# The product of C with the heads' decays, made by GpSimd instead of VectorE

## What was changed

`decayed_c` moves, with its waits and its semaphore, from VectorE's program to GpSimd's. There it stands behind the sums of squares of the unit before and ahead of the decay of the state. Buffers, loads and the other lists are as before.

```diff
@@ GpSimd
+            def decayed_c(g, u):
+
+                g, u = (g + 1, 0) if u == UNITS else (g, u)
+                c = u % C
+                if c:
+                    ge(pool, s_eb[u % 2], eb_landed(g, u).times(16))
+                    if c == 1:
+                        ge(pool, s_bc, At(g, 5, 5))
+                    pool.tensor_tensor(eb[:, u % 2], eb[:, u % 2], c_cur[:, c][:, None, :].to_broadcast([P, HH, P]),
+                                       ALU.mult).then_inc(s_cd, 1)
+
@@
                         y_lo(U - 1)
                         sum_squares(U - 1, (u - 1) % C)
+                    if not (is_last(g) and u == UNITS - 1):
+                        decayed_c(g, u + 1)
                     if 0 < u % C < C - 1:
                         decay_state(g, u)
                     for t in early_split(g, u):
@@ VectorE
-            def decayed_c(g, u):
-
-                g, u = (g + 1, 0) if u == UNITS else (g, u)
-                c = u % C
-                if c:
-                    ge(dve, s_eb[u % 2], eb_landed(g, u).times(16))
-                    if c == 1:
-                        ge(dve, s_bc, At(g, 5, 5))
-                    dve.tensor_tensor(eb[:, u % 2], eb[:, u % 2], c_cur[:, c][:, None, :].to_broadcast([P, HH, P]),
-                                      ALU.mult).then_inc(s_cd, 1)
-
@@
                         split_wo(g, u // C)
                     if not (is_last(g) and u == UNITS - 1):
-                        decayed_c(g, u + 1)
                         clamp(g, u + 1)
                     add_skip(g, u)
                     gate_of(g, u)
```

## What the kernel has to compute

```python
A_cumsum = jnp.cumsum(Ac, axis=-1)
M = Gm * jnp.transpose(Lmat, (0, 2, 3, 4, 1))
Y_diag = jnp.einsum('bclsh,bcshp->bclhp', M, xch)
states = new_states[:, :-1]
state_decay = jnp.transpose(jnp.exp(A_cumsum), (0, 2, 3, 1))
Y_off = jnp.einsum('bclhn,bchpn->bclhp', Cch, states) * state_decay[..., None]
y = (Y_diag + Y_off).reshape(Bz, L, H, P) + D_residual
var = jnp.mean(jnp.square(y), axis=-1, keepdims=True)
y = y * jax.lax.rsqrt(var + EPS) * norm_w
y = y * jax.nn.silu(gate)
return y @ out_proj_w.T
```

## The kernel as it stood

| | us |
|---|---|
| median of 3 runs | 2016.69 (2012.69 to 2017.7) |
| the profiled execution | 2018.17, span 2016.5 |
| TensorE (PE) busy | 1801.6 (89%) |
| VectorE (DVE) busy | 1403.7 (70%) |
| ScalarE (ACT) busy | 1172.9 (58%) |
| GpSimd (POOL) busy | 1204.1 (60%) |
| chain that ended last, by engine | PE 43%, DVE 20%, issue 10%, ACT 8%, DMA 4%, POOL 0% |
| of that chain, `eb` on VectorE (L1009) | 1% |
| TensorE waits for `x_tm` of VectorE (L972) | 61.6, in 53 waits |
| VectorE waits for the DMA into `eb` | 252.2, in 63 waits |

### One profiled run, no edit

How to read it: one execution, slowest core, us unless ns; L and a number is a source line. 1 busy time by engine, 2 the same in 40 slices (tenths; PEclk the granted TensorE clock), 3 DMA queues, 4 the chain that set the end, 5 groups by cost and what they waited for, 6 DMA issues and landing times.

```text
span 2016.5 us, 33077 instructions
## 1 busy us (share of the span) xinstructions
PE 1801.6 (89%) x10246; PEld 1350.9 (67%) x10372; DVE 1403.7 (70%) x1590; ACT 1172.9 (58%) x1528; POOL 1204.1 (60%) x1238
## 2 busy tenths in 40 slices
PE   6778989998988989899898989989898899989896
PEld 5556766676766767667665767667676676767664
DVE  7667776777667785677857767567766778586744
ACT  4456665666646666466655566656564666565542
POOL 5336764676646666466745766457654667557653
PEclk9899999999989999899998999989999999999988
DMA  3334443443434444444443444444443444435331
GB/s 117 97 113 152 146 136 119 150 148 127 145 113 130 134 137 126 123 150 138 133 124 116 154 135 129 125 134 148 139 132 113 146 137 139 131 126 175 123 128 63
DMA packets 214931, 264.78 MB, mean 131 GB/s; under 512 B 17377, under 2 KB 153697, under 8 KB 214724
## 3 DMA queue, kind: packets, MB, share of 16 engines
q1 hardware_dynamic: 214724, 262.28, 40.9%
HBM read 190.01 MB, written 72.22 MB: 130 GB/s over the span
## 4 chain that ended last, share of the span: by engine, by line
PE 43%; DVE 20%; issue 10%; ACT 8%; DMA 4%; SPq 1%; DVEq 1%; ACTq 0%; POOL 0%
PE pa L1220 25%; DVE cv L960 8%; PE p_out L1220 4%; DVE m_t L989 4%; PE p_y L1271 3%; PE p_st L1287 3%; PE p_y L1275 3%; PE p_xb L1244 2%; DMA sgx_d<-cv 2%; ACT L907 2%; DVE x_tm L972 2%; ACT xT L779 1%; DVE eb L1009 1%; ACT sg_out L760 1%; PE p_xb L1220 1%
## 5 line engine op out<-in xcount | busy, mean ns | idle before, releaser
L1220 PE MATMUL pa<-xn_hi,w_hi 128*128 128x512 f32 x1160 | 504.4, 435 | 32.0 <-issue 18.3
L1220 PE MATMUL pa<-xn_lo,w_hi 128*128 128x512 f32 x1160 | 470.7, 406 | 0.0
L1220 PE MATMUL pa<-xn_hi,w_lo 128*128 128x512 f32 x1160 | 469.8, 405 | 0.0
L960 DVE SCALAR_TENSOR_TENSOR cv<-raw,w_par,cv 128x1023 f32<-128x1023 f32 (+2 forms) x240 | 374.2, 1559 | 69.1 <-ACT cv L769 60.6
L649 POOL TENSOR_TENSOR yg_lo<-yg,yg_hi 128x512 fp32r<-128x512 f32 x128 | 186.9, 1460 | 274.6 <-ACT yg_hi L800 274.3
L1009 DVE TENSOR_TENSOR eb<-eb,c_cur 128x1024 f32<-128x1024 f32 x112 | 169.3, 1512 | 252.5 <-DMA eb<-e_d 252.2
L602 POOL TENSOR_TENSOR w_lo<-w_raw,w_hi 128x512 fp32r<-128x512 f32 x144 | 194.7, 1352 | 240.8 <-DVE cv L960 143.5
L1220 PEld LDWEIGHTS pa<-xn_hi,w_hi 128*128 128x128 f32 x1160 | 228.4, 197 | 83.4 <-issue 27.9
L625 POOL TENSOR_TENSOR xdt<-x_tm,tm 128x512 f32<-128x512 f32 x128 | 146.9, 1147 | 227.2 <-PE p_y L1275 117.7
L1220 PE MATMUL p_out<-wo_hi,yg_hi 128*128 128x512 f32 x512 | 237.1, 463 | 48.2 <-DVE wo_lo L1048 42.0
L754 ACT ACTIVATE raw<-pa 128x512 f32<-128x512 f32 x160 | 94.1, 594 | 307.7 <-PE pa L1220 307.7
(11 more groups left out here) (201 smaller groups left out, 3233.2 us busy)
## 6 DMA issues: line engine op xcount, KB each, us to landing
sgx_in<-sgx_d SPq DMA_DIRECT2D x128, 512.0 KB, 3.7
eb<-e_d SPq DMA_DIRECT2D x112, 512.0 KB, 4.6
w_raw<-w_in SPq DMA_DIRECT2D x145, 260.0 KB, 3.9
sgx_d<-sg_out SPq DMA_DIRECT2D x68, 512.0 KB, 3.8
sgx_d<-cv SPq DMA_DIRECT2D x60, 512.0 KB, 3.7
wo_raw<-w_out SPq DMA_DIRECT2D x16, 1032.0 KB, 8.2
acc<-hidden SPq DMA_DIRECT2D x4, 512.0 KB, 5.5
seg_r<-seg_d SPq DMA_DIRECT2D x128, 6.0 KB
```

Source lines behind the costliest of these rows:

```text
L960: dve.scalar_tensor_tensor(out=cv[:, j:L], in0=raw[:, 0:L - j], scalar=w_par[:, t.slot, 3 - j:4 - j], in1=cv[:, j:L], op0=ALU.mult, op1=AL ...
L1220: ins = pe.matmul(out, a, b, start=first and i == 0, stop=last and i == n - 1)
```

## On the chip

New time over old: 1.0167, so slower.

The changed kernel takes 2050.45 us (median of 4 runs, 2046.41 to 2051.26) against 2016.77 us before (4 runs): a ratio of 1.0167, 95% interval 1.0148 to 1.0186. It is slower by 33.7 us where some 27 us less was forecast.

What follows compares the result with a forecast made beforehand. The prediction took TensorE to bound the kernel, busy 89% of the span. Its terms, 29 + 8 - 10, gave some 27 us off 2016.77 us: 1990 us, range 1972 to 2014 us.

Steps and rivals of the forecast that it cites:

- TensorE bounds the kernel, and what can be won is mostly its waits: Whole kernel: TensorE busy 89% of the span; its waits for transposed x from PSUM are the largest steady item.
- GpSimd needs about 2.1 us for the product: In 112 of 128 units, the 128x1024 float32 product takes GpSimd about 2.1 us, against VectorE's median of 1.37 us.
- 29 us in the units that split the output weights: Two units per group: TensorE's 1.81 us wait before its second transposes all comes back, 16 units, 29 us.
- some 8 us elsewhere: Most other units gain nothing, as the add waits for p_y; a few gain about half a microsecond, perhaps 8 us together.
- 10 us taken off the gain for the taps that GpSimd's longer work stretches: VectorE's taps, 3.91 us undisturbed and 5.23 us beside GpSimd's work, lengthen as that work slides under them: about 10 us lost.
- No loss by the order: Where the load lands last, GpSimd waits, multiplies 2.1 us, decays 1.0 us; next state still about 3.6 us after landing: no gain.
- The way to the other side: GpSimd hands over split weights and decayed states too late, stretching taps half a microsecond in most units: 2035 us; slower 0.12.
- GpSimd's waits for the loads might hurt by themselves: Part of the 2035 us case: late loads hold GpSimd in order, so it hands over its work too late.

## Looking back

### Why the prediction was wrong

The main cause: on GpSimd the product reads SBUF beside VectorE's instructions with two SBUF inputs, and it stands ahead of the decay of the state and pushes back what follows it. By these two ways it costs 69 us, twice what VectorE's relief is worth. With the product left out, and only the wait for its load kept on GpSimd, the kernel took 1981.3 us, 0.983 of the kernel before; with it, 2050.5 us, 1.017 of it. With write-only memsets of about the same length, placed behind the decay, it took 1974.1 us, again 0.983 of the kernel before.

- **TensorE bounds the kernel, and what can be won is mostly its waits: right for this change.** It was busy 1801.6 us before and 1803.0 us after. Its waits grew from 20.5 to 24.3 us per group, about 30 us over eight groups, where the two profiled executions lie 28.2 us apart.
- **GpSimd needs about 2.1 us for the product: somewhat low.** The median in the changed kernel was 2.37 us. The Trainium skill, GPSIMD Engine Reference, section Elementwise — side-by-side cycle accounting, gives 4497 ns for a two-input float32 operation of 2048 elements; half of that, an estimate of 2.25 us, lies between the two.
- **Taking the product off VectorE gives back 29 us in the units that split the output weights and some 8 us elsewhere: nearly right by itself.** Without any product the kernel gained 34 us. In the changed kernel, too, TensorE's waits for x and B in those units fell from 3.8 to 0.6 us per group, 26 us over eight groups. But there the split ended later, and the wait for it grew from 6.0 to 9.0 us, which took nearly all of that back.
- **10 us taken off the gain for the taps that GpSimd's longer work stretches: the term that failed.** The direction was right and the size far too small. In the thirteenth unit VectorE's taps had an idle GpSimd beside them before, and the product's load lands just as they begin: they went from 3.92 to 6.60 us. The weights' split and the gate product, which also read two inputs from SBUF, weren't counted. In a group's second unit the split took 4.61 us after 3.71, and not beside the product: the decay and the low part of the weights, pushed back by it, now lay beside the split. Over the whole kernel VectorE was busy 1320.4 us with the product on GpSimd and 1253.7 us with the product left out, 67 us less for the same instructions. With the product put behind the decay, so that mainly this way was left, the kernel still took 2032.1 us, 51 us above the one without the product.
- **No loss by the order, since in the unit with the latest load the next state comes as late as before: wrong in going from that unit to the others.** In it the next state did come 3.9 us after the product could start, against a forecast of 3.6. In other units the decay had long been done and now came last: VectorE's waits for it rose from 7.9 to 38.8 us. With memsets in place of the product ahead of the decay, which read nothing but hold the decay up somewhat longer than the product does, those waits came to 86.4 us and the kernel took 2033.9 us.
- **The way to the other side** (late decays and stretched taps, 2035 us) named the mechanism that was met, with too small a price and a chance of only 0.12 for slower. That GpSimd's waits for the loads might hurt by themselves, as it also supposed, did not hold: with 169 us of them the kernel without the product was the fastest but one.

### What to carry to other kernels

GpSimd is not free room for VectorE's work because it shows 60% busy: before an operation is moved there, look on the timeline at what VectorE will be running beside it, and, if the operation reads SBUF, count a VectorE instruction with two SBUF inputs that meets it as held until it ends. Then look at what stands behind the new place in GpSimd's list in every kind of unit, not only where the load is latest: it comes later, and it may now lie beside other instructions of VectorE. Two costs that each lead to the same wait have to be cured together: here putting the operation behind the decay gave back 15 us, making it write only gave back 18 us, and both gave 69.

### What the runs showed of the hardware

VectorE and GpSimd did not share, they took turns by whole instructions. Three taps that take 1.3 us each alone took 1.30, 3.30 and 1.96 us beside a product of 2.81 us and a decay of 2.02 us on GpSimd, which take 2.36 and 1.04 us undisturbed. The Trainium skill, SBUF — State Buffer, section Who interferes with whom, says that a VectorE instruction with two SBUF inputs contends with a GpSimd instruction that reads SBUF and not with one that only writes it. By that rule the memsets should leave the taps alone, and the trace agrees: 3.92 us with memsets beside them. The same section says that a VectorE instruction with at most one SBUF input, outside the two-port modes, does not contend; that agrees as well, as the product with the mask (`m_t`), with one input in PSUM, took 1.28 us beside two GpSimd operations of 1.04 us each, all three at their undisturbed length.

A wait of TensorE can cost more than its own length. In the second unit of a group in the changed kernel it waited 4.19 us for the split of the output weights. The next matmuls took 0.63 us each and began 0.43 us apart; from some 6 us after the wait on, matmuls of the same size took 0.39 us and began 0.23 us apart. The granted clock, as a share of full speed, was 1.00 before the wait and 0.59 in the mean after it, so that most of that stretch ran at the lower of the clock's two levels (1.2 and 2.4 GHz). The stretch, its length, the busy time of PE, PEld, DVE, ACT and POOL with their instructions, the clock, and the DMA's share and GB/s:

```profile
1100.00:1112.00 12.00, 11.69 (x74) 8.62 (x72) 8.09 (x9) 8.71 (x13) 9.89 (x9) 1.00 0.36 119
...
1116.00:1122.00 6.00, 6.00 (x19) 4.68 (x20) 5.03 (x8) 3.64 (x6) 1.77 (x2) 0.59 0.23 67
```
